# PE's list of blocks as whole numbers, loaded a step ahead, and a third slot for weighed rows

## The chip, the cores and the metric

One core of a Trainium2 chip. The time is that of one execution on the device in microseconds (us), the median of the runs shown. The engines are PE (matrix), DVE (vector), ACT (scalar), POOL (GpSimd, which here issues the gathers) and SP (which here issues the other transfers). "PEq" and "PEldq" in rows are instructions of PE's own queue that use no array: register arithmetic, waits, branches.

## The reference, cut to what matters

A graph network over 3125 nodes and 100000 edges, sorted by target node. Three of its steps are sums over edges:

```python
msg = hw.reshape(N_REL * num_nodes, -1)[edge_type * num_nodes + src] * norm[:, None]
out = jax.ops.segment_sum(msg, dst, num_segments=num_nodes)          # pass "norm", 128 columns
...
alpha = ex / (den[dst] + 1e-16)                                      # passes "att8", two layers
out = jax.ops.segment_sum(h[src] * alpha[:, :, None], dst, num_segments=n)   # 8 heads of 64 columns
```

The other layers, two plain convolutions, a gated mean and a last attention layer of one head, are computed in other stages that the change leaves alone.

## The kernel before

The nodes stand in 25 windows ("blocks") of 128 nodes, the sorted edges in tiles of 128. A tile that touches two windows is visited once for each, so there are 808 visits (V), done in 202 steps (NB) of four (BATCH). A list on the chip tells which window each visit belongs to; it is computed at the start, as the edges are data.

In a pass, in the loops `loop_turns` (L381), each engine works through the 202 steps: four written out, then 33 turns of a loop with six steps written out in each (so that slots modulo 2 and 3 are constants), then a tail. For a step b:

- SP loads the step's target numbers (L561 to L567). POOL gathers four tiles' rows into `rows_g`, one indirect transfer per visit (L646 to L655), 12 slots; a slot is free again when its row is weighed (attention) or summed (norm).
- DVE, in visit b (L1701), makes the transposed one-hots of b (`turn_onehot`, L1646), then weighs batch b−1 (L1704): it joins the looked-up values (L1653), multiplies factors, and makes one-hots and weighed rows (`weigh_onehots` L1661, `weigh_rows` L1678). These have two slots, so DVE first waits (L1672, L1681) until PE has summed all rows of batch b−3 (as b−1 is weighed).
- PE, in visit b (`visit`, L1104), reads one packed word from `step_pack` into a register (`windows_of`, L390), sums batch b−2 (`sum_row`, L1087) and looks up batch b (`look_up`, L1075), row by row in turn. A sum is a float32 matmul of the one-hot with the weighed row into one of two accumulation banks, chosen by the window's lowest bit; an attention row has two halves of 260 columns. Ahead of rows 0 and 2 PE waits for `sums_free` against a register (L1092): the window of the later of the two rows, plus a constant, so that ACT has emptied the bank two windows back.
- ACT copies a finished window out of its bank and clears it (`evict`, L804).

Each word of `step_pack` holds two batches: that of b−2 and that of b. A batch takes 8 bits: the first window as a number of 5 bits, and three single bits, each saying whether the next visit goes on to the next window. So windows are chained by additions (L396 to L398):

```python
found.append((packed >> at_bit) & (2 ** PASS_BITS - 1) if at_bit else packed & (2 ** PASS_BITS - 1))
for k in range(BATCH - 1):
    found.append(found[-1] + ((packed >> (at_bit + PASS_BITS + k)) & 1))
```

These are register instructions in PE's queue, in the same order of issue as the matmuls, each placed where its value is used: for the wait (L1092), for the bank (L1100) and for the look-up's address (L1082). Thresholds of waits that count steps are register sums too (L1080, L1081, L1097). DVE builds the list once at the start (L1348 to L1357).

Of the kernel before, what the change touches and what calls it, by code (L numbers as in the profile page):

```python
# [26 lines left out]
I32 = mybir.dt.int32  # L27
# [28 lines left out]
LOOK_UPS_FIRST = False  # L56
# [15 lines left out]
BATCH_BITS = PASS_BITS + BATCH - 1  # L72
# [3 lines left out]
LN_EPS = 1e-5  # L76
SLOPE = 0.2
# [42 lines left out]
def gnn_kernel(nc, a, out):  # L120
    ctx = ExitStack()
    with ctx:
        def sb(name, shape, dt=F32):
            return ctx.enter_context(nc.sbuf_tensor(name, shape, dt))
# [36 lines left out]
        step_pack = sb("step_pack", [P, NB + 2], I32)  # L161
# [7 lines left out]
        arena = sb("arena", [P, 26400])  # L169
# [32 lines left out]
        rows_w = arena[:, 19856:24016].rearrange("p (s b c) -> p s b c", s=2, b=BATCH)  # L202
        onehot = arena[:, 24016:25040].rearrange("p (s b c) -> p s b c", s=2, b=BATCH)
        onehot_t = arena[:, 25040:25552].bitcast(BF16).rearrange("p (s c) -> p s c", s=2)
        targets_f = arena[:, 25552:26320].bitcast(F16).rearrange("p (s c) -> p s c", s=3)
# [59 lines left out]
        window_f = sb("window_f", [P, VL])  # L265
        group_f = sb("group_f", [P, VL])
# [90 lines left out]
        def later(n, at):  # L357

            return not isinstance(n, int) or n >= at
# [29 lines left out]

        def windows_of(eng, b):  # L390

            packed = eng.value_load(step_pack[0:1, b:b + 1] if isinstance(b, int) else step_pack[0:1, bass.ds(b, 1)],
                                    min_val=0, max_val=2 ** (2 * BATCH_BITS) - 1)
            found = []
            for at_bit in (0, BATCH_BITS):
                found.append((packed >> at_bit) & (2 ** PASS_BITS - 1) if at_bit else packed & (2 ** PASS_BITS - 1))  # L396
                for k in range(BATCH - 1):
                    found.append(found[-1] + ((packed >> (at_bit + PASS_BITS + k)) & 1))  # L398
            windows = [nc.s_assert_within(eng.snap(w), 0, WINDOWS - 1, skip_runtime_bounds_check_because="the packed list holds windows only")
                       for w in found]  # L400
            return windows[:BATCH], windows[BATCH:]
# [463 lines left out]
        def _(pe):  # L865
# [94 lines left out]
            for phase, (kind, what) in enumerate(PHASES):  # L960
# [110 lines left out]
                elif kind == "pass":  # L1071
# [3 lines left out]
                    def look_up(b, s, found, rows):  # L1075

                        for k in rows:
                            if k == 0:
                                if later(b, 2):
                                    pe.wait_ge(sem("joined"), at["joined"] + b - 1)  # L1080
                                pe.wait_ge(sem("onehot_turned"), at["onehot_turned"] + b + 1)  # L1081
                            last = pe.matmul(banks[:, 4 + s, k * n_values:(k + 1) * n_values], onehot_t[:, s, k * P:(k + 1) * P],  # L1082
                                             values[:, bass.ds(found[k], 1), 0:n_values], start=True, stop=True)
                            if k == BATCH - 1:
                                last.then_inc(sem("looked_up"), 1)

                    def sum_row(b, s, r, turn, found, k):  # L1087
                        cols, halves = (D, 1) if what == "norm" else (HALF, 2)
                        bank = nc.s_assert_within(pe.snap((found[k] & 1) << 10), 0, 1024, skip_runtime_bounds_check_because="one bit")
                        if k % 2 == 0:  # L1090

                            pe.wait_ge(sem("sums_free"), found[k + 1] + (at["sums_free"] + 1))  # L1092
                            pe.sem_inc(sem("sum_begun"), 1)
                        if what == "norm" and k == 0:
                            for q in range(BATCH):
                                pe.wait_ge(sem(f"gathered{r * BATCH + q}"), at[f"gathered{r * BATCH + q}"] + turn * 16 + 16)
                        pe.wait_ge(sem("weighted"), at["weighted"] + b * BATCH + k + 1)  # L1097
                        for x in range(halves):
                            row = rows_g[:, r * BATCH + k, 0:D] if what == "norm" else rows_w[:, s, k, x * HALF:(x + 1) * HALF]
                            last = pe.matmul(flat_banks[:, bass.ds(bank + 512 * x, cols)], onehot[:, s, k, :], row,  # L1100
                                             start=False, stop=True, skip_group_check=True)
                        last.then_inc(sem("sum_ready"), 1)

                    def visit(b, s, r, turn):  # L1104
                        two_ago, this = windows_of(pe, b)
                        if not later(b, 2):
                            look_up(b, s, this, range(BATCH))
                            return
                        if LOOK_UPS_FIRST:
                            look_up(b, s, this, range(BATCH))  # L1110
# [5 lines left out]
                    def last_sums(b, s, r, turn):  # L1116
                        for x in range(2):
                            two_ago, _ = windows_of(pe, b + x)
                            for k in range(BATCH):
                                sum_row(b - 2 + x, (s + x) % 2, (b - 2 + x) % 3, (b - 2 + x) // 3, two_ago, k)  # L1120

                    loop_turns(pe, visit, last_sums)
# [39 lines left out]
        def _(dve):  # L1162
# [186 lines left out]
            packed, of_one, step_of = group_f[:, 0:NB + 2], visit_dst[:, 0:NB], visit_type[:, 0:NB]  # L1349
            step(dve.tensor_copy(of_one, by_batch[:, 0:NB, 0]))  # L1350
            for k in range(BATCH - 1):
                tt(step_of, by_batch[:, 0:NB, k + 1], by_batch[:, 0:NB, k], ALU.subtract)
                step(dve.scalar_tensor_tensor(out=of_one, in0=step_of, scalar=float(2 ** (PASS_BITS + k)), in1=of_one, op0=ALU.mult, op1=ALU.add))
            step(dve.memset(packed[:, 0:2], 0.0))
            step(dve.tensor_copy(packed[:, 2:NB + 2], of_one))
            step(dve.scalar_tensor_tensor(out=packed[:, 0:NB], in0=of_one, scalar=float(2 ** BATCH_BITS), in1=packed[:, 0:NB], op0=ALU.mult, op1=ALU.add))
# [88 lines left out]
            for phase, (kind, what) in enumerate(PHASES):  # L1445
# [190 lines left out]
                elif kind == "pass":  # L1636
# [24 lines left out]
                    def weigh_onehots(b, s, r, turn):  # L1661

                        dve.tensor_tensor(rel_hot[:, :, :], iota_rel[:, :, :], of_batch(visit_type, b).unsqueeze(2).to_broadcast([P, BATCH, R]),
                                          ALU.is_equal).then_inc(sem("factor_made"), 1)
                        join_look_up(b, s, R)
                        dve.wait_ge(sem("factor_made"), at["factor_made"] + 2 * b + 1)
                        dve.tensor_tensor(factor[:, :, 0:R], rel_hot[:, :, :], looked_up[:, :, 0:R], ALU.mult).then_inc(sem("factor_made"), 1)
                        dve.wait_ge(sem("factor_made"), at["factor_made"] + 2 * b + 2)
                        dve.tensor_reduce(coef[:, :], factor[:, :, 0:R], AX, ALU.add).then_inc(sem("coef_made"), 1)  # L1669
                        if later(b, 2):  # L1670

                            dve.wait_ge(sem("sum_ready"), at["sum_ready"] + b * BATCH - BATCH)  # L1672
                        dve.wait_ge(sem("coef_made"), at["coef_made"] + b + 1)
                        for k in range(BATCH):
                            dve.tensor_scalar(onehot[:, s, k, :], iota_col[:, :], visit_dst[:, bass.ds(b * BATCH + k, 1)], coef[:, k:k + 1],  # L1675
                                              ALU.is_equal, ALU.mult).then_inc(sem("weighted"), 1)

                    def weigh_rows(b, s, r, turn):  # L1678
                        if later(b, 2):

                            dve.wait_ge(sem("sum_ready"), at["sum_ready"] + b * BATCH - BATCH)  # L1681
                        dve.tensor_tensor(onehot[:, s, :, :], iota_ps.unsqueeze(1).to_broadcast([P, BATCH, P]),  # L1682
# [7 lines left out]
                        dve.tensor_tensor(rows_w[:, s, :, HC:HC + HEADS], factor[:, :, 0:HEADS], factor[:, :, HEADS:2 * HEADS], ALU.max  # L1690
                                          ).then_inc(sem("coef_made"), 1)
                        dve.wait_ge(sem("coef_made"), at["coef_made"] + 2 * b + 2)
                        for k in range(0, BATCH, AT_ONCE):
                            dve.tensor_tensor(rows_w[:, s, k:k + AT_ONCE, 0:HC].rearrange("p b (h c) -> p b h c", h=HEADS),  # L1694
# [69 lines left out]
```

## Time and profile before

| what | us |
|---|---|
| median of three runs | 5517.63 (5505.32 to 5524.84) |
| the profiled execution | 5494.53 |
| its span, first to last instruction | 5492.7 |
| pass "norm", first to last gather | 1266.8 to 2301.7 |
| first attention pass, first to last gather | 2617.1 to 3702.5 |
| second attention pass, first to last gather | 3912.7 to 4998.3 |

The profile is of one execution. Busy time counts instructions that use an engine's data path; register, branch and wait instructions are not busy time and are seen only line by line. A number behind "<-" is what a view holds to have ended an idle time. "issue" means that nothing in the profile released it. PEclk is the granted clock of PE, as a share of full speed.

### The profile page before, as it was taken

What the parts mean: (1) busy time and instruction counts of PE and PEld (TensorE: products, weight loads), DVE (VectorE), ACT (ScalarE), POOL (GpSimd) and SP (SyncE); (2) the same over time, 40 slices, a digit from 0 to 9 for tenths busy, and PEclk for the clock granted to TensorE, in tenths of its full rate; (3) what the DMA queues carried; (4) which work ended last, traced back from release to release, by engine and by line L of the source; (5) the groups of instructions that cost most, each with busy time, mean ns of one, the idle gap of its engine ahead of it and who ended that gap; (6) DMA issues with size and microseconds to landing.
All of it is one profiled execution on the core that took longest, in us unless ns stands there. A gap on an engine that the chain in (4) does not pass through costs nothing.

```text
span 5492.7 us, 100786 instructions
## 1 busy us (share of the span) xinstructions
PE 3892.0 (71%) x18840; PEld 2782.4 (51%) x18841; DVE 3549.0 (65%) x9152; ACT 937.1 (17%) x2494; POOL 2466.8 (45%) x2488
## 2 busy tenths in 40 slices
PE   6555557995555556587777777774777777774788
PEld 3321115864444444375555555554555555553688
DVE  8959995213444444434777777774477777777698
ACT  8702452021000000014000000002100000001554
POOL 0000000005777777500666666660376666672343
PEclk9979999995555555598999999997899999997899
DMA  2001236752332222262777777770577777773233
GB/s 59 2 2 49 91 115 247 283 202 82 77 77 76 76 77 76 57 263 97 223 223 224 224 223 224 224 219 23 160 227 224 224 223 224 224 224 93 93 136 109
DMA packets 329862, 820.44 MB, mean 149 GB/s; under 512 B 67152, under 2 KB 186912, under 8 KB 316961
## 3 DMA queue, kind: packets, MB, share of 16 engines
q0 software_dynamic: 155136, 489.97, 30.2%
q1 hardware_dynamic: 174625, 329.21, 17.9%
q8 instruction: 53, 0.87, 0.1%
q14 instruction: 48, 0.39, 0.0%
HBM read 748.34 MB, written 70.61 MB: 149 GB/s over the span
## 4 chain that ended last, share of the span: by engine, by line
PE 46%; DVE 29%; issue 14%; ACT 5%; DMA 2%; DVEq 2%; POOL 1%; ACTq 0%; SPq 0%; POOLq 0%
PE banks L1100 29%; PE banks L976 7%; DVE arena L1694 7%; DVE looked_up_values L1656 3%; PE banks L954 3%; PE banks L1147 3%; DVE arena L1393 2%; DVE arena L1182 2%; DVE arena L1608 1%; DVE factor L1687 1%; DVE arena L1611 1%; DVE arena L1675 1%; DVE x_cur L1439 1%; ACT arena L700 1%; DVE arena L1690 1%
## 5 line engine op out<-in xcount | busy, mean ns | idle before, releaser
L1100 PE MATMUL banks<-arena 128*128 128x260 f32 (+1 forms) x8080 | 2331.2, 424 | 874.2 <-issue 477.8
L1100 PEld LDWEIGHTS banks<-arena 128*128 128x128 f32 x8080 | 1506.1, 214 | 1494.8 <-issue 1288.2
L653 POOL DMA_INDIRECT arena<-att_table,visit_src x1616 | 1527.7, 945 | 676.7 <-issue 377.3
L653 POOL DMA_INDIRECT arena<-rel_table,visit_rel_row x808 | 768.2, 951 | 1526.2 <-DVEq L1639 1258.5
L1694 DVE TENSOR_TENSOR arena<-arena,banks 128x1024 f32<-128x1024 f32 x808 | 949.8, 1217 | 42.2
L809 ACT ACTIVATE arena<-banks 128x260 f32 (+3 forms) x125 | 40.2, 363 | 3168.7 <-PE banks L1100 3168.7
L1682 DVE TENSOR_TENSOR arena<-banks,visit_dst 128x512 f32<-128x512 f32 x404 | 279.3, 691 | 435.4 <-PE banks L1100 435.3
L1656 DVE TENSOR_REDUCE looked_up_values<-banks 128x64 f32<-128x192 f32 (+1 forms) x606 | 192.2, 317 | 534.2 <-PE banks L1082 534.2
L1082 PE MATMUL banks<-parts,arena 128*128 x2424 | 485.0, 200 | 53.9 <-DVE arena L1651 49.3
L954 PE MATMUL banks<-arena 128*128 128x400 f16 x1184 | 276.8, 342 | 204.0 <-DVE arena L1393 115.5
L1082 PEld LDWEIGHTS banks<-parts,arena 128*128 128x128 bf16 x2424 | 271.6, 112 | 104.7 <-issue 57.7
L1393 DVE TENSOR_SCALAR arena<-iota_c,za 128x400 f16<-128x400 f16 x1184 | 323.6, 313 | 0.0
L954 PEld LDWEIGHTS banks<-arena 128*128 128x128 f16 x1184 | 68.9, 98 | 411.9 <-issue 411.5
L1675 DVE TENSOR_SCALAR arena<-iota_col,visit_dst,coef 128x128 f32<-128x128 f32 x808 | 235.1, 362 | 39.3 <-DVE coef L1669 39.0
L1390 DVE TENSOR_TENSOR arena<-iota,za 128x256 f16<-128x256 f16 x592 | 244.8, 414 | 0.2 <-DVE banks L1382 0.2
L616 POOL TENSOR_TENSOR arena<-uf,arena 128x3200 f32<-128x3200 f32 x25 | 153.5, 6142 | 174.0 <-DMA arena<-target_rows 174.0
L871 PE MATMUL banks<-arena 128*128 128x200 f16 x792 | 163.4, 360 | 86.1 <-ACT arena L705 84.6
L1651 DVE TENSOR_SCALAR arena<-arena,iota_part 128x512 bf16<-128x512 f16 x606 | 214.1, 353 | 10.2 <-DMA arena<-visit_rows 10.2
L1054 PE MATMUL banks<-arena,ones 128*128 128x128 f32 x1250 | 151.1, 283 | 59.4 <-DVE arena L1611 59.4
L742 ACT ACTIVATE arena<-arena,uf 128x128 f32<-128x128 f32 x625 | 185.1, 387 | 18.0 <-DMA arena<-target_rows 14.4
L1054 PEld LDWEIGHTS banks<-arena,ones 128*128 128x128 f32 x1250 | 146.7, 198 | 64.6 <-DVE arena L1611 37.6
L1222 DVE TENSOR_SCALAR arena<-iota_deg,arena 128x200 f16<-128x200 f16 x792 | 177.0, 265 | 0.1
(283 smaller groups left out, 3911.9 us busy)
## 6 DMA issues: line engine op xcount, KB each, us to landing
arena<-c_matrix SPq DMA_DIRECT2D x36, 3200.0 KB, 10.5
arena<-visit_rows SPq DMA_DIRECT2D x606, 128.0 KB, 3.3
arena<-c_matrix SPq DMA_DIRECT2D x28, 1600.0 KB, 6.8
c_matrix<-arena SPq DMA_DIRECT2D x200, 200.0 KB, 1.9
arena<-att_table,visit_src POOLq DMA_INDIRECT x1616, 3.9
rel_table<-arena SPq DMA_DIRECT2D x26, 512.0 KB, 2.7
att_table<-arena SPq DMA_DIRECT2D x52, 256.0 KB, 2.0
arena<-rel_table,visit_rel_row POOLq DMA_INDIRECT x808, 2.5
```

The lines of the kernel that those rows point to most:

```text
L653: pool.indirect_dma_start(rows_g[:, n % ROW_SLOTS, 0:cols], None, table, bass.IndirectOffsetOnAxis(ap=index[:, n:n + 1], axis=0)).then_inc ...
L954: last = pe.matmul(banks[:, bass.ds(bank, 1), 0:C_COLS], lo_hot[:, k, b, :], key_hot[:, k, b, :], start=False, stop=True, skip_group_check ...
L976: last = pe.matmul(banks[:, g % 2, 0:n * P], rows_of[:, h, 0:D], counts[:, 0:n * CW_BLOCK, h, :], start=(h == 0), stop=(what == "mean" and ...
L1054: last = pe.matmul(into, pe_rows, weights[:, :, h, :], start=(h == 0), stop=(j >= LOOP_W and h == WINDOWS - 1))
L1082: last = pe.matmul(banks[:, 4 + s, k * n_values:(k + 1) * n_values], onehot_t[:, s, k * P:(k + 1) * P], values[:, bass.ds(found[k], 1), 0: ...
L1100: last = pe.matmul(flat_banks[:, bass.ds(bank + 512 * x, cols)], onehot[:, s, k, :], row, start=False, stop=True, skip_group_check=True)
L1390: dve.tensor_tensor(lo_hot[:, k, :, :], iota_16[:, :].unsqueeze(1).to_broadcast([P, CB, P]), c_lo[:, bass.ds(n, 1), :].rearrange("p v b -> ...
L1393: last = dve.tensor_scalar(key_hot[:, k, b, :], iota_c[:, :], c_key[:, bass.ds(n, 1), b:b + 1].rearrange("p v b -> p (v b)"), None, ALU.is ...
L1656: dve.tensor_reduce(looked_up[:, :, 0:n_values], banks[:, 4 + s, 0:BATCH * 3 * n_values].rearrange("p (b c v) -> p b v c", b=BATCH, c=3), ...
L1675: dve.tensor_scalar(onehot[:, s, k, :], iota_col[:, :], visit_dst[:, bass.ds(b * BATCH + k, 1)], coef[:, k:k + 1], ALU.is_equal, ALU.mult) ...
L1682: dve.tensor_tensor(onehot[:, s, :, :], iota_ps.unsqueeze(1).to_broadcast([P, BATCH, P]), of_batch(visit_dst, b).unsqueeze(2).to_broadcast ...
L1694: dve.tensor_tensor(rows_w[:, s, k:k + AT_ONCE, 0:HC].rearrange("p b (h c) -> p b h c", h=HEADS), rows_g[:, r * BATCH + k:r * BATCH + k + ...
```

## The change

The packed word now holds one batch, as four whole numbers of 5 bits. PE loads the word of step b+1 in step b, behind row 1 (`AHEAD_ROW`), keeps it for the look-ups of its own step, and for the sums two steps later. At the top of each loop turn, the three words that are then alive are loaded again. A window is cut out by a shift and a mask, the bank by a shift and a mask with 1024 (the bank's distance in columns). One-hots and weighed rows get three slots, so DVE waits for the sums of one batch earlier. The arena grows to hold them, and two scratch rows of the list building move into it.

```diff
-BATCH_BITS = PASS_BITS + BATCH - 1
+BATCH_BITS = PASS_BITS * BATCH
+AHEAD_ROW = 1
-        step_pack = sb("step_pack", [P, NB + 2], I32)
+        step_pack = sb("step_pack", [P, NB], I32)
-        rows_w = arena[:, 19856:24016].rearrange("p (s b c) -> p s b c", s=2, b=BATCH)
-        onehot = arena[:, 24016:25040].rearrange("p (s b c) -> p s b c", s=2, b=BATCH)
+        rows_w = arena[:, 19856:26096].rearrange("p (s b c) -> p s b c", s=3, b=BATCH)
+        onehot = arena[:, 26096:27632].rearrange("p (s b c) -> p s b c", s=3, b=BATCH)
-        window_f = sb("window_f", [P, VL])
+        window_f = arena[:, 26400:26400 + VL]
...
+                    def load_list(b):
+
+                        return pe.value_load(step_pack[0:1, b:b + 1] if isinstance(b, int) else step_pack[0:1, bass.ds(b, 1)],
+                                             min_val=0, max_val=2 ** BATCH_BITS - 1)
+
+                    def window_of(packed, k):
+
+                        found = (packed >> (PASS_BITS * k)) & (2 ** PASS_BITS - 1) if k else packed & (2 ** PASS_BITS - 1)
...
+                    def bank_of(packed, k):
+
+                        found = (packed << (10 - PASS_BITS * k)) & 1024 if PASS_BITS * k <= 10 else (packed >> (PASS_BITS * k - 10)) & 1024
...
-                    def visit(b, s, r, turn):
-                        two_ago, this = windows_of(pe, b)
...
-                        for k in range(BATCH):
-                            sum_row(b - 2, s, (r - 2) % 3, turn - (r < 2), two_ago, k)
-                            if not LOOK_UPS_FIRST:
-                                look_up(b, s, this, (k,))
+                    def visit(b, s, r, turn, two_ago, this, ahead):
+                        following = None
                         for k in range(BATCH):
+                            if two_ago is not None:
+                                if k % 2 == 0:
+
+                                    pe.wait_ge(sem("sums_free"), window_of(two_ago, k + 1) + (at["sums_free"] + 1))
+                                    pe.sem_inc(sem("sum_begun"), 1)
+                                sum_row(b - 2, (r - 2) % 3, turn - (r < 2), k, bank_of(two_ago, k))
+                            if this is not None:
+                                look_up(b, s, k, window_of(this, k))
+                            if ahead is not None and k == AHEAD_ROW:
+                                following = load_list(ahead)
+                        return following
...
+                    lists = [None, None, load_list(0)]
+                    for b in range(4):
+                        lists.append(visit(b, b % 2, b % 3, b // 3, lists[b], lists[b + 2], b + 1 if b < 3 else None))
+                    with pe.Fori(0, (NB - 4) // 6) as i:
+                        lists = [load_list(i * 6 + 2 + k) for k in range(3)]
+                        for k in range(6):
+                            lists.append(visit(i * 6 + 4 + k, k % 2, (k + 4) % 3, i * 2 + (k + 4) // 3, lists[k], lists[k + 2], i * 6 + 5 + k if k < 5 else None))
+                    for b in (NB, NB + 1):
+                        visit(b, b % 2, b % 3, b // 3, load_list(b - 2), None, None)
...
-                        if later(b, 2):
+                        if later(b, 3):
 
-                            dve.wait_ge(sem("sum_ready"), at["sum_ready"] + b * BATCH - BATCH)
+                            dve.wait_ge(sem("sum_ready"), at["sum_ready"] + b * BATCH - 2 * BATCH)
...
-                            dve.tensor_scalar(onehot[:, s, k, :], iota_col[:, :], visit_dst[:, bass.ds(b * BATCH + k, 1)], coef[:, k:k + 1],
+                            dve.tensor_scalar(onehot[:, r, k, :], iota_col[:, :], visit_dst[:, bass.ds(b * BATCH + k, 1)], coef[:, k:k + 1],
```

The wait and the slot change in the same way for the attention passes, and DVE's list building shrinks from ten operations to five.

## Rows read from the trace of the kernel before

**Rows 1.** The page, part 1: busy us (share of the span) xinstructions.

```profile
PE 3892.0 (71%) x18840; PEld 2782.4 (51%) x18841; DVE 3549.0 (65%) x9152; ACT 937.1 (17%) x2494; POOL 2466.8 (45%) x2488
```

**Rows 2.** Line L385, PE's loop branch, in norm and first attention pass (duration, first to last start).

```profile
L385 PEldq COMPARE_BRANCH  x33: 79/218/218, 1314.8 to 2305.1; - x33
...
L385 PEldq COMPARE_BRANCH  x33: 79/218/218, 2670.0 to 3710.7; - x33
```

**Rows 3.** Windows, one of norm and one of attention: engines busy (xinstructions), PEclk, DMA.

```profile
core 0: us, PE busy (x) PEld busy (x) DVE busy (x) ACT busy (x) POOL busy (x), PEclk, DMA share, GB/s
1400.00:2200.00 800.00, 476.18 (x1863) 331.34 (x1862) 330.85 (x1398) 10.61 (x38) 590.30 (x622) 0.50 0.29 76
2700.00:3600.00 900.00, 714.53 (x3321) 516.17 (x3321) 681.31 (x1329) 25.91 (x76) 628.53 (x666) 1.00 0.76 224
```

**Rows 4.** Waits, 2700 to 3600 us: who waited for whom, us in total, times, longest.

```profile
PEld banks L1100 <- issue: 284.7, 332, 1.6
DVE arena L1682 <- PE banks L1100: 182.8, 166, 1.4
...
POOL arena L653 <- DVE arena L1694: 118.8, 166, 1.0
PE banks L1100 <- DVE arena L1694: 33.5, 138, 0.3
```

**Rows 5.** Waits, 1400 to 2200 us.

```profile
DVE looked_up_values L1656 <- PE banks L1082: 411.8, 155, 3.2
PE banks L1100 <- DVE arena L1675: 220.3, 141, 2.0
```

**Rows 6.** Timeline of PE's weight loads at the head of norm: start us, us.

```profile
1270.20 0.10 PEld L1082 LDWEIGHTS banks<-parts,arena 128*128 128x128 bf16 x1 [0.27 <-issue]
1270.53 0.10 PEld L1082 LDWEIGHTS banks<-parts,arena 128*128 128x128 bf16 x1 [0.22 <-issue]
1271.51 0.10 PEld L1082 LDWEIGHTS banks<-parts,arena 128*128 128x128 bf16 x1 [0.88 <-issue]
```

**Rows 7.** PE's queue by line, whole trace: count, duration ns min/median/max, first to last.

```profile
L1092 PEldq ALU_OP  x3636: 32/36/36, 1273.2 to 5012.3; - x192
L1092 PEldq FUSED_REGOPS  x1818: 40/46/77, 1273.5 to 5012.4; - x182
...
L1082 PEldq ALU_OP  x4848: 36/36/36, 1269.2 to 5006.2; - x194
...
L1100 PEldq ALU_OP  x2424: 32/36/36, 1274.0 to 5013.0; - x187
...
L392 PEldq FUSED_REGOPS  x1107: 46/161/178, 1262.4 to 5010.4; - x185
L392 PEldq TENSOR_LOAD <-step_pack x612: 296/301/323, 1262.0 to 5010.0; - x153
```

**Rows 8.** The two thresholds of the look-up's waits, first attention pass.

```profile
L1080 PEldq ALU_OP  x66: 36/36/36, 2639.0 to 3685.7; - x66
...
L1081 PEldq ALU_OP  x198: 32/36/36, 2639.1 to 3707.1; - x198
```

**Rows 9.** Timeline of POOL in norm.

```profile
1806.92 0.95 POOL L653 DMA_INDIRECT arena<-rel_table,visit_rel_row  x1 [0.30 <-issue]
1808.17 0.94 POOL L653 DMA_INDIRECT arena<-rel_table,visit_rel_row  x1 [0.30 <-issue]
```

**Rows 10.** Timeline of PE where the granted clock rises, first attention pass.

```profile
2627.93 2.10 PE L1100 MATMUL banks<-arena 128*128 128x260 f32 x4 [4.63 <-DVE arena L1694]
2629.82 0.25 PE L1082 MATMUL banks<-parts,arena 128*128 x1
2629.89 2.08 PE L1100 MATMUL banks<-arena 128*128 128x260 f32 x4
...
2632.92 1.12 PE L1100 MATMUL banks<-arena 128*128 128x260 f32 x4
...
2633.91 0.47 PE L1100 MATMUL banks<-arena 128*128 128x260 f32 x1
```

**Rows 11.** Line L1360, the first of DVE behind the list building: what it waited for.

```profile
  PE banks L921: 26.9, 1
```

More of the change, by code:

```diff
@@ L55 @@
 AT_ONCE = 2
-LOOK_UPS_FIRST = False
 BATCHES = 2 + -(-(-(-TILES // UNROLL) - 2) // UNROLL) * UNROLL
@@ L166, in gnn_kernel @@
         visit_type = sb("visit_type", [P, VL])
-        arena = sb("arena", [P, 26400])
+        arena = sb("arena", [P, 28912])
         za_all = sb("za", [P, W, D])
@@ L201, in gnn_kernel @@
         rows_g = arena[:, 13520:13520 + ROW_SLOTS * ROW].rearrange("p (s c) -> p s c", c=ROW)
-        rows_w = arena[:, 19856:24016].rearrange("p (s b c) -> p s b c", s=2, b=BATCH)
-        onehot = arena[:, 24016:25040].rearrange("p (s b c) -> p s b c", s=2, b=BATCH)
-        onehot_t = arena[:, 25040:25552].bitcast(BF16).rearrange("p (s c) -> p s c", s=2)
-        targets_f = arena[:, 25552:26320].bitcast(F16).rearrange("p (s c) -> p s c", s=3)
+        rows_w = arena[:, 19856:26096].rearrange("p (s b c) -> p s b c", s=3, b=BATCH)
+        onehot = arena[:, 26096:27632].rearrange("p (s b c) -> p s b c", s=3, b=BATCH)
+        onehot_t = arena[:, 27632:28144].bitcast(BF16).rearrange("p (s c) -> p s c", s=2)
+        targets_f = arena[:, 28144:28912].bitcast(F16).rearrange("p (s c) -> p s c", s=3)
         look_parts = sb("parts", [P, W * 3 * 2 * HEADS], BF16)
@@ L264, in gnn_kernel @@
         step_col = sb("step_col", [P, 4])
-        window_f = sb("window_f", [P, VL])
-        group_f = sb("group_f", [P, VL])
+        window_f = arena[:, 26400:26400 + VL]
+        group_f = arena[:, 27296:27296 + VL]
         reached = w_flat[:, 0:2 * CV].rearrange("p (c v) -> p c v", c=2)
@@ L388, in loop_turns @@
             tail(NB, NB % 2, NB % 3, NB // 3)
[L390 to L401, printed above, removed]
         def loop_batches(eng, body):
@@ L1073, in _ @@
                     flat_banks = banks[:, :, :].rearrange("p k c -> p (k c)")
-                    def look_up(b, s, found, rows):
-                        for k in rows:
-                            if k == 0:
-                                if later(b, 2):
[L1080 to L1085, printed above, removed]
@@ L1087, in sum_row @@
-                    def sum_row(b, s, r, turn, found, k):
+                    def load_list(b):
[3 more added lines that the diff above has]
+                        found = (packed >> (PASS_BITS * k)) & (2 ** PASS_BITS - 1) if k else packed & (2 ** PASS_BITS - 1)
+                        return nc.s_assert_within(pe.snap(found), 0, WINDOWS - 1, skip_runtime_bounds_check_because="the packed list holds windows only")
@@ new lines, in bank_of, with look_up @@
+                    def bank_of(packed, k):
+                        found = (packed << (10 - PASS_BITS * k)) & 1024 if PASS_BITS * k <= 10 else (packed >> (PASS_BITS * k - 10)) & 1024
+                        return nc.s_assert_within(pe.snap(found), 0, 1024, skip_runtime_bounds_check_because="one bit")
+                    def look_up(b, s, k, window):
+                        if k == 0:
+                            if later(b, 2):
+                                pe.wait_ge(sem("joined"), at["joined"] + b - 1)
+                            pe.wait_ge(sem("onehot_turned"), at["onehot_turned"] + b + 1)
+                        last = pe.matmul(banks[:, 4 + s, k * n_values:(k + 1) * n_values], onehot_t[:, s, k * P:(k + 1) * P],
+                                         values[:, bass.ds(window, 1), 0:n_values], start=True, stop=True)
+                        if k == BATCH - 1:
+                            last.then_inc(sem("looked_up"), 1)
@@ L1088, in sum_row @@
+                    def sum_row(b, r, turn, k, bank):
                         cols, halves = (D, 1) if what == "norm" else (HALF, 2)
[L1089 to L1093, printed above, removed]
                         if what == "norm" and k == 0:
@@ L1098, in sum_row @@
                         for x in range(halves):
-                            row = rows_g[:, r * BATCH + k, 0:D] if what == "norm" else rows_w[:, s, k, x * HALF:(x + 1) * HALF]
-                            last = pe.matmul(flat_banks[:, bass.ds(bank + 512 * x, cols)], onehot[:, s, k, :], row,
+                            row = rows_g[:, r * BATCH + k, 0:D] if what == "norm" else rows_w[:, r, k, x * HALF:(x + 1) * HALF]
+                            last = pe.matmul(flat_banks[:, bass.ds(bank + 512 * x, cols)], onehot[:, r, k, :], row,
@@ L1101, in sum_row @@
                                              start=False, stop=True, skip_group_check=True)
                         last.then_inc(sem("sum_ready"), 1)
-                    def visit(b, s, r, turn):
-                        two_ago, this = windows_of(pe, b)
[L1106 to L1110, printed above, removed]
-                        for k in range(BATCH):
-                            sum_row(b - 2, s, (r - 2) % 3, turn - (r < 2), two_ago, k)
-                            if not LOOK_UPS_FIRST:
-                                look_up(b, s, this, (k,))
@@ L1116, in last_sums @@
-                    def last_sums(b, s, r, turn):
-                        for x in range(2):
-                            two_ago, _ = windows_of(pe, b + x)
-                            for k in range(BATCH):
-                                sum_row(b - 2 + x, (s + x) % 2, (b - 2 + x) % 3, (b - 2 + x) // 3, two_ago, k)
-                    loop_turns(pe, visit, last_sums)
+                    def visit(b, s, r, turn, two_ago, this, ahead):
+                        following = None
+                        for k in range(BATCH):
+                            if two_ago is not None:
[8 more added lines that the diff above has]
+                        return following
@@ L1348, in _ @@
             by_batch = window_f[:, :].rearrange("p (b v) -> p b v", v=BATCH)
[L1349 to L1356, printed above, removed]
+            packed = group_f[:, 0:NB]
+            step(dve.tensor_copy(packed, by_batch[:, 0:NB, 0]))
+            for k in range(1, BATCH):
+                step(dve.scalar_tensor_tensor(out=packed, in0=by_batch[:, 0:NB, k], scalar=float(2 ** (PASS_BITS * k)), in1=packed, op0=ALU.mult, op1=ALU.add))
             step(dve.tensor_copy(step_pack[:, :], packed))
```

11 lines of the change are left out of this document (5 added, 6 removed).

## The prediction

> **What bounds the kernel now.** Order of reading: the page, the loop branches, the windows, the waits, then the instructions of PE's own queue line by line. On the page no engine is full: PE 71%, DVE 65% of the span [rows 1]. The change lives in three passes of 202 steps ("norm" once, "att8" twice). Each pass runs 33 turns of six steps, and each turn ends in one branch of PE's queue. Branch to branch a norm turn takes (2305.1 − 1314.8)/32 = 30.95 us and an attention turn (3710.7 − 2670.0)/32 = 32.52 us [rows 2]; the second attention pass repeats the first. That is 5.16 and 5.42 us a step; together the loops hold 33 × (30.95 + 2 × 32.52) = 3168 us.
>
> In an attention stretch of 900 us (166 steps) PE multiplies for 714.5 and DVE works for 681.3, so 4.3 and 4.1 us of each 5.42 [rows 3]. DVE idles 182.8 us waiting for PE's sums, 1.1 us a step; POOL idles 118.8 us waiting for DVE; PE's own longest entry is "issue", with 284.7 us before weight loads and nothing else that released them [rows 4]. Everybody waits for PE, and PE waits for nobody: its queue is busy with register instructions. The 33.5 us that PE's row puts down to DVE L1694 are no real wait: in visit b PE sums batch b−2, which DVE weighed a visit earlier. The norm pass looks alike: DVE idles 411.8 us for PE's look-ups, 2.65 us a step, so the 220.3 us that PE is said to wait for DVE L1675 cannot be the bound [rows 5].
>
> How dear is a register instruction? At the head of the norm pass PE only looks up. Each look-up there needs three of them (shift, mask, address) and starts 0.33 us after the one before; where the load of the list stands between, it starts 0.98 us after [rows 6]. So one costs about 0.10 us, and a load with its check 0.65 us. The record of one lasts only 36 ns [rows 7]; by the durations the sum below would be 0.2 us a turn (22 × 0.036 less, 2 × 0.30 of load more) or 13 us over the attention passes, by the spacing it is 1.2 us a turn. I take the spacing, since that is what the next instruction feels. The Trainium skill (Perfetto Trace Analysis, Sequencer-only Instruction) says that only the execution of such an instruction is profiled and its wait and push are not; the trace agrees, 36 ns against 0.10 us.
>
> **The change part by part, for one turn.**
>
> *Decoding for the wait on sums_free.* Before: 3636 + 1818 instructions at L1092 over 606 steps, nine a step [rows 7], because windows were chained from bits. After: a whole number needs shift, mask and add, twice a step, so six. But rows 1 and 3 of a batch are decoded for its look-ups two steps earlier, from the same loaded word. Does the program keep such a value? The rows show that it does with another one: the "joined" threshold of a step (b−1) equals the "onehot_turned" threshold of two steps earlier (b+1). L1081 is made anew in all 198 steps of a pass's loop, L1080 in only 66, two of each six [rows 8]. So I expect two adds in four steps of six and six instructions in the first two: 4 × 7 + 2 × 3 = 34 fewer, −3.4 us.
>
> *The bank.* Before, one mask per row at L1100 (2424 over 606 steps, four a step [rows 7]), as the window was at hand. Now it is cut from the word: shift and mask, without the shift where it is by 0 (row 2). 6 × 3 = 18 more, +1.8 us.
>
> *Look-ups.* Eight plain instructions a step at L1082 [rows 7]; the first row's number now begins at bit 0 and loses its shift: 6 fewer, −0.6 us. The fused address instructions lose an add or a shift; those that do more last some 0.01 to 0.02 us longer, eight a step: −0.5 to −0.9 us at most, 0 at least; I take −0.5.
>
> *Loads.* Six a turn before. After: three at the turn's top and five ahead (after row 1; the sixth step loads none), eight. 1107 − 612 = 495 address instructions show that five of six loads also need one of those [rows 7]: two more loads cost 2 × (0.65 + 0.10) = +1.5 us. From the nearest rows this is bounded by 0.30 (the load alone) and 0.98 each [rows 6, 7], so 0.6 to 2.0. Moving a load from the step's start to behind row 1 costs nothing: it delays rows 2 and 3 instead of 0 and 1, in a queue that is serial anyway, and two attention rows at full clock need 2 us of multiplying per half step of 2.7 [rows 10]. No DMA moves, and SP's and POOL's queues keep their order. Outside the loops six loads a pass stay six.
>
> Sum: −3.4 + 1.8 − 0.6 − 0.5 + 1.5 = **−1.2 us a turn**, between −0.6 (loads dearer, addresses no shorter) and −1.5.
>
> *Third slots.* DVE no longer waits for the sums of the batch before last, 1.1 us a step. I cost this at 0 on the path: DVE's 4.1 us lie beside PE's 5.4. If PE's step came under 4.3 us, DVE would be late next. Bound: below 0 by nothing, as PE's wait on DVE is not real; above 0 by nothing, as a wait only goes.
>
> *List building.* DVE does five steps where it did ten, 2 us less, while it waits 26.9 us for PE's L921 anyway [rows 11]: 0. The larger arena and the moved scratch move no instruction: 0.
>
> *What is late next.* POOL issues gathers 1.25 us apart, 0.94 busy and 0.30 between, when nothing holds it [rows 9]. Four a step make 30.0 us a turn. In the attention passes 32.5 − 1.2 = 31.3 us stays above that. The norm turn would be 29.75: POOL stops it at 30.0, so −0.95; I take −0.9, as PE must also wait for the last landing now and then.
>
> In all: 33 × (2 × −1.2 − 0.9) = **−109 us**. The profiled execution took 5494.53 us, span 5492.7; it becomes 5386. The median of the runs is 5517.63, 23 us above, so the forecast for the median is **5409 us**, −2.0%. A difference under 0.3% (17 us; the three runs lie 20 apart) could not be told from none.
>
> **Rivals.**
>
> *Values are not kept (slower).* If each window is decoded afresh where it is used, the first two steps' sum holds for all six: (−3 + 3 − 1) × 0.1 × 6 = −0.6, fused −0.5, loads +1.5: +0.4 us a turn, the place being the turn's top where three loads stand in a row. Norm's turn also goes up. 99 × 0.4 = +40 us: 5557. It decides once fewer than some 10 register instructions a turn fall away. For it: nothing yet in the trace keeps a field of a loaded word for two steps. Against: rows 8 show just this keeping for a threshold. 8%.
>
> *The clock falls (slower).* The turn's top gets 1.5 us more without a matmul. The norm pass ran with a granted clock of 0.50, the 1.2 GHz level, all through, the attention passes at 1.00, 2.4 GHz [rows 3]. At the lower level one attention row takes 1.96 us instead of 0.99 [rows 10], so a step 7.8 us, 2.4 more than now. One such step a turn is +160 − 109: 5568; from 45 of 404 steps on the gain is gone. For it: PE's utilisation in these passes is not full, and norm shows that a pass can stay low. Against: gaps of a microsecond in every step leave it at 1.00 now, and the mean share of multiplying rises. 5%. The Trainium skill (TensorE: Matmul & The Clock Gate, Part 1) calls the low level the default, which activity lifts; by that rule longer gaps speak against this change, and the attention rows do not show it happening.
>
> *Uneven steps.* After the change the first step of a turn is some 7.5 us, the others 5.0 to 3.9. DVE and POOL, at 4.1 and 5.0, cannot follow the short ones. POOL may run 12 rows ahead, which evens most of it out. If it did not, attention turns would gain half, −0.6, and norm −0.6: 33 × −1.8 = −59: 5459. 13%.
>
> *The loads ahead hide nothing* is already in the sum: a load holds up the queue for 0.65 us wherever it stands, as its check right behind it needs the word. If a load ahead did pass beside the multiplying, eight times 0.30 us a turn [rows 7] would go too, and POOL's 30.0 would stop all three passes: 33 × (2 × −2.5 − 0.95) = −196, 5321. Against: 612 of the fused instructions at L392 are such checks, one per load [rows 7]. 2%.
>
> **How the numbers follow.** Forecast 72%, uneven steps 13%, values not kept 8%, clock 5%, hidden loads 2%. Low end: −1.5 a turn and norm at 30.0 give −130, 5387, less 10 for the spread of runs: 5377. High end: the uneven case at 5459 plus 10: 5470. That holds the two first cases, 85% less their edges. Faster by over 0.3%: 0.84; within: 0.05 (a weaker "not kept"); slower: 0.11.
>
> **What would show it.** PE's loop branches 31.3 us apart in the attention passes, 30.05 in norm. On the line of the wait for sums_free 99 × (4 × 2 + 2 × 6) = 1980 instructions in the loops instead of 99 × 54 = 5346, if values are kept; 3564 if not. Loads 810 instead of 612. DVE's wait for sums before the one-hots gone; POOL in norm without gaps beyond 0.30. Wrong, if the attention turn is not shorter, if PE's granted clock there is under 1.00, or if PE waits for gathers in attention.

## The result: nearly twice the forecast gain, and POOL's floor reached in all three passes

The median went from 5517.9 to 5319.15 us, a ratio of 0.9643 (0.9622 to 0.9663), −3.6% where −2.0% was forecast. It lies 58 us under the low end of the range. The profiled execution took 5317.48 us, its span is 5315.7. In the comparisons of the experiments the kernel before took 5500.23 to 5511.28 us in the median, so up to some 18 of the 199 us between the medians belong to its executions here and not to the change; the turns below are free of that.

The page of the changed kernel, part 1, beside [rows 1]:

```profile
PE 3873.4 (73%) x18840; PEld 2822.3 (53%) x18841; DVE 3556.4 (67%) x9146; ACT 937.0 (18%) x2494; POOL 2469.3 (46%) x2488
```

The work is the same but for six instructions of DVE (9152 before): building the list takes five operations where it took eleven, one more than the ten counted ahead of the result. The page says only that the span is shorter. The loop branches of PE say where. Line L1118 of the changed kernel, norm and first attention pass, against [rows 2]:

```profile
L1118 PEldq COMPARE_BRANCH  x33: 76/208/208, 1312.1 to 2274.9; - x33
...
L1118 PEldq COMPARE_BRANCH  x33: 76/208/208, 2640.8 to 3602.5; - x33
```

A norm turn takes (2274.9 − 1312.1)/32 = 30.09 us, 0.86 less, as forecast (−0.9). An attention turn takes (3602.5 − 2640.8)/32 = 30.05, and 30.05 again in the second pass: 2.47 less, where 1.2 was forecast. The loops give 33 × (0.86 + 2 × 2.47) = 191 us. The two spans differ by 177: from the last loop branch of the second attention pass to the end the profile before took 486 us and this one 497. In the profiles of the experiments, which leave the stages there alone, it took 489 to 502, so this part moves from execution to execution.

Who waits, 2700 to 3600 us of the changed kernel, against [rows 4] (who for whom, us, times, longest):

```profile
PEld banks L1096 <- issue: 190.1, 205, 2.7
...
DVE looked_up_values L1653 <- PE banks L1083: 108.9, 123, 4.0
POOL arena L640 <- DVE arena L1691: 44.5, 146, 0.3
...
DVE factor L1684 <- DMA arena<-att_table,visit_src: 26.5, 44, 1.4
```

DVE's wait for sums ahead of its one-hots (182.8 us) is gone, as the third slot intends; of what is left of its waits 108.9 us are for look-ups and 26.5 for gathered rows. POOL's wait for DVE shrank from 118.8 us with a longest of 1.0 to 44.5 with a longest of 0.3, and 0.3 is no more than the pause that POOL makes between any two gathers [rows 9]. So POOL hardly waits any more. Its line in the two passes (duration ns, first to last start):

```profile
L640 POOL DMA_INDIRECT arena<-rel_table,visit_rel_row x808: 940/945/1294, 1266.8 to 2279.1; - x162
...
L640 POOL DMA_INDIRECT arena<-att_table,visit_src x808: 942/947/1191, 2590.4 to 3600.6; - x162
```

(3600.6 − 2590.4)/807 = 1.252 us from gather to gather in attention, and (2279.1 − 1266.8)/807 = 1.254 in norm. Twenty-four of them are 30.0 us, a turn. The floor that the prediction gave to norm alone holds all three passes.

PE's queue in the changed kernel, line by line, against [rows 7] (list load, wait on sums_free, bank, look-up; count, duration ns):

```profile
L1064 PEldq TENSOR_LOAD <-step_pack x810: 296/302/337, 1262.1 to 4821.6; - x162
...
L1106 PEldq ALU_OP  x2028: 36/36/36, 1272.9 to 4824.3; - x185
...
L1096 PEldq ALU_OP  x3636: 32/36/36, 1273.7 to 4824.9; - x192
...
L1083 PEldq ALU_OP  x4242: 32/36/36, 1269.2 to 4817.9; - x193
```

On the wait's line 1980 of the 2028 stand in the loops, the very count forecast for values that are kept. Loads are 810, as forecast. Look-ups have 4848 − 4242 = 606 fewer, one a step, as forecast. The bank has 3636 − 2424 = 1212 more, two a step, and three were forecast. That is the first error.

An attention turn's list, by the time from the start of one instruction to the start of the next, averaged over 30 turns of the first attention pass of each trace (in the second pass the parts differ from these by at most 0.05):

| part of PE's list | before, us | after, us | difference | forecast |
|---|---|---|---|---|
| decoding for the wait on sums_free | 5.54 | 1.99 | −3.55 | −3.4 |
| bank, plain instructions | 2.37 | 3.54 | +1.17 | +1.8 |
| look-ups, plain instructions | 4.73 | 4.08 | −0.65 | −0.6 |
| fused address instructions of sums and look-ups | 9.86 | 9.07 | −0.79 | −0.5 |
| list loads with check and address | 4.50 | 5.96 | +1.45 | +1.5 |
| thresholds, semaphores, branch | 5.53 | 5.42 | −0.10 | 0 |
| sum | 32.52 | 30.05 | −2.47 | −1.2 |

The list of an attention turn is as long as the turn, without a long wait in it: PE's queue and POOL both stand at 30.0. Whether this is two bounds side by side or one that sets the pace of the other, the trace can't tell. The experiments can.

The granted clock did not stay at 1.00, on which the forecast counted. Three windows of the first attention pass, the first over a turn's top (engines busy, PEclk, DMA share, GB/s), and PE's matmuls there:

```profile
3000.00:3010.00 10.00, 7.60 (x26) 5.57 (x25) 6.94 (x12) 1.36 (x4) 7.56 (x9) 0.70 0.84 251
3010.00:3020.00 10.00, 9.77 (x49) 7.40 (x47) 7.83 (x16) 0.00 (x0) 7.57 (x9) 0.96 0.83 231
3020.00:3030.00 10.00, 9.18 (x48) 6.95 (x46) 9.32 (x21) 0.00 (x0) 7.56 (x9) 1.00 0.83 250
```

```profile
3000.99 1.12 PE L1096 MATMUL banks<-arena 128*128 128x260 f32 x4
3001.95 0.19 PE L1083 MATMUL banks<-parts,arena 128*128 x1
3004.53 2.10 PE L1096 MATMUL banks<-arena 128*128 128x260 f32 x4 [2.40 <-issue]
3006.42 0.25 PE L1083 MATMUL banks<-parts,arena 128*128 x1
3006.50 2.08 PE L1096 MATMUL banks<-arena 128*128 128x260 f32 x4
```

While the queue loads three words, PE has no matmul for 2.40 us; the next rows take 2.10 us in place of 1.12, the lower level of 1.2 GHz, and two windows on the clock is at 2.4 GHz again. It happened in 19 of the 32 turns between the first pass's branches and in 18 of the second's; before, in none. The Trainium skill (TensorE: Matmul & The Clock Gate, Part 1) has activity lift a low default level; these rows agree. It costs almost nothing: a row is four matmuls in the trace, and turns with five to seven slow ones take 29.96 to 30.10 us, like those without (29.96 to 30.12); only the one turn in each pass with thirteen takes 30.96 and 30.98. The stretch shown is of such a turn, the dearest of its pass.

### The profile page after: what moved, and what is told of

Its sections match the earlier page's. It is cut to its first block, busy times and chain, and to the rows that moved or that the text cites. A ratio compares the mean times of both kernels' runs of the same rounds, so it can differ in the third digit from the quotient of the medians.

```text
span 5315.7 us, 98718 instructions
## 1 busy us (share of the span) xinstructions
PE 3873.4 (73%) x18840; PEld 2822.3 (53%) x18841; DVE 3556.4 (67%) x9146; ACT 937.0 (18%) x2494; POOL 2469.3 (46%) x2488
## 4 chain that ended last, share of the span: by engine, by line
PE 48%; DVE 25%; issue 14%; ACT 5%; DMA 3%; POOL 2%; DVEq 1%; ACTq 1%; SPq 0%; POOLq 0%
PE banks L1096 29%; PE banks L963 8%; DVE arena L1691 5%; PE banks L941 3%; PE banks L1148 3%; DVE looked_up_values L1653 2%; POOL arena L640 2%; DVE arena L1183 2%; DVE arena L1390 2%; DVE arena L1672 2%; DVE arena L1605 2%; DVE x_cur L1436 1%; DVE arena L1608 1%; ACT arena L687 1%; ACT arena L692 1%
## 5 line engine op out<-in xcount | busy, mean ns | idle before, releaser
L1096 PEld LDWEIGHTS banks<-arena 128*128 128x128 f32 x8080 | 1545.1, 219 | 1261.3 <-issue 995.1
L1083 PEld LDWEIGHTS banks<-parts,arena 128*128 128x128 bf16 x2424 | 283.9, 117 | 110.6 <-issue 58.8
```

## The experiments

The theory: PE's list and POOL's gathers are two bounds of the attention passes that happen to meet at 30.0 us a turn; norm is POOL's alone; slots, the place of a load and uneven steps are worth next to nothing. The rivals: one of the two is not a bound; the slots carry the extra gain; loads ahead are hidden, the case to which the prediction gave 5321 us and 2%, and which the time fits to 2 us.

**PE's list shorter.** Eighteen steps per loop turn of PE:

```diff
-with pe.Fori(0, (NB - 4) // 6) as i:
-    lists = [load_list(i * 6 + 2 + k) for k in range(3)]
-    for k in range(6):
+with pe.Fori(0, (NB - 4) // 18) as i:
+    lists = [load_list(i * 18 + 2 + k) for k in range(3)]
+    for k in range(18):
...
```

> The changed kernel with 18 steps written out per loop turn of PE in place of six (11 turns); the other engines keep their loops. For each six steps PE's list then has 6.67 loads in place of 8, 7.3 fewer plain register instructions and a third of the loop's branch: -0.99 - 0.71 - 0.33 = -2.0 us, from 30.0 to 28.0 in attention and from 28.5 (without its waits) to 26.4 in norm. Theory (POOL's gathers, 24 x 1.25 = 30.0 us, hold all three passes of the changed kernel, and PE's list only just reaches as far): six steps still take 30.0 us, the time stays at 5319, at most 10 less, ratio to before 0.962 to 0.964. Rival (PE's list alone sets the attention passes): -2.0 x 66 = -132, 5187, ratio 0.940.

Measured: 5318.7 us, ratio 0.9665 (0.9645 to 0.9685). Six steps take 30.02 us in attention and 30.14 in norm. The list lost 2 us for each six steps and the time did not move: POOL is a bound. (The ratio lies over the 0.962 to 0.964 expected because the kernel before took 5500.73 in this comparison; the time is the 5319 expected.) The waits of 2700 to 3400 us show it from DVE's side:

```profile
DVE factor L1684 <- DMA arena<-att_table,visit_src: 95.5, 122, 1.6
...
DVE looked_up_values L1653 <- PE banks L1083: 15.6, 17, 3.0
```

DVE now waits for gathered rows (95.5 us in 700) and hardly for PE any more.

**POOL's floor lower.** The gather of every fourth visit left out after the first three steps:

```diff
 for n in range(V):
+    if n >= ROW_SLOTS and n % BATCH == BATCH - 1:
+        continue
```

> The changed kernel with the gather of every fourth visit left out after the first three steps (its rows are those of an earlier step): POOL's floor falls from 30.0 to 22.5 us a turn. Theory (both PE's list, 30.0, and POOL, 30.0, hold attention; POOL alone holds norm, where PE's list takes 28.5): attention stays at 30.0 us a turn, norm falls to 28.5, -1.6 x 33 = -53, 5266, ratio 0.954. Rival (POOL alone holds attention, and PE's list is shorter than it looks): attention falls too, by over 1 us a turn, under 5200.

Measured: 5251.74 us, ratio 0.9542 (0.9522 to 0.9562). PE's branches, norm and first attention pass:

```profile
L1120 PEldq COMPARE_BRANCH  x33: 76/208/208, 1311.7 to 2222.6; - x33
...
L1120 PEldq COMPARE_BRANCH  x33: 76/208/208, 2583.6 to 3546.3; - x33
```

Norm fell to (2222.6 − 1311.7)/32 = 28.47 us a turn, which is PE's list there without its waits for gathers (at the line of that wait the changed kernel spends 3.0 us of a norm turn, this run 1.3 and the kernel before 1.4). Attention stayed at 30.08. So PE's list is a bound of attention too, and norm's list became as much shorter (30.95 − 28.47 = 2.48) as attention's; it was POOL that let only 0.86 of it show.

**Both.** The two edits together:

> Both edits of the two runs before: every fourth gather left out and 18 steps per turn of PE. Theory (two bounds that stand side by side): now both are eased, attention falls to 28.0 us for six steps and norm to 26.4 to 26.6: -(2.0 x 66 + 3.5 x 33) = -248, 5071, ratio 0.919. Rival (a third bound at 30, DVE or the transfers, whose share of time was 0.84): attention stays above 29.5, 5200 or more.

Measured: 5066.31 us, ratio 0.9208 (0.9188 to 0.9228). Branches of norm and the first attention pass, now eleven turns of 18 steps:

```profile
L1120 PEldq COMPARE_BRANCH  x11: 76/208/208, 1365.7 to 2164.4; - x11
...
L1120 PEldq COMPARE_BRANCH  x11: 76/208/217, 2580.8 to 3422.1; - x11
```

For six steps that is (3422.1 − 2580.8)/30 = 28.04 us in attention and 26.62 in norm, as worked out. Either edit alone gave nothing in attention, both give 2.0 us a turn: two bounds at the same height.

**Values not kept.** The windows for the wait decoded in a form that the look-ups don't share:

```diff
+def window_again(packed, k):
+    found = ((packed >> (PASS_BITS * k)) + 32) & (2 ** PASS_BITS - 1)
...
-pe.wait_ge(sem("sums_free"), window_of(two_ago, k + 1) + (at["sums_free"] + 1))
+pe.wait_ge(sem("sums_free"), window_again(two_ago, k + 1) + (at["sums_free"] + 1))
```

> The changed kernel, but the windows for the wait on sums_free are decoded in another form (32 is added before the mask), so that no value of the look-ups two steps earlier can be used: 36 instructions a turn on that line in place of 20, all else the same. Theory (a register instruction costs about 0.10 us of PE's list, and PE's list and POOL both stand at 30.0 in attention): attention 31.6 us a turn, norm 30.1 (28.5 + 1.6, just POOL's floor): +1.6 x 66 = +106, 5425, ratio 0.983. Rival (POOL alone holds attention and PE's list has slack): no change, 5319. Rival (the recorded 36 ns are the cost): +0.6 x 66 = +38, 5357.

Measured: 5436.87 us, ratio 0.988 (0.9859 to 0.9901); attention turns of 31.91 and 31.87 us, norm 30.27. The wait's line:

```profile
L1111 PEldq ALU_OP  x3228: 32/36/36, 1274.3 to 4949.1; - x190
L1111 PEldq FUSED_REGOPS  x408: 60/82/83, 1287.4 to 4948.9; - x136
```

3636 instructions over 606 steps, six a step, in place of 20 a turn. In the list the line went from 1.99 to 3.70 us a turn, 0.107 us for each of the 16; the turn grew by 1.84. By the recorded 36 ns it would have been 0.6. The rule that prices the list by spacing holds, and keeping these windows carries 66 × 1.84 + 33 × 0.18 = 127 us of the gain by the turns, 118 by the medians (5436.87 and 5319.15). The run does not take all keeping away: in the last four steps of a turn the line has three plain instructions for each wait where a shift, two additions and a mask stand in the program, so the shift is still that of the look-ups; in the first two steps one of the three is fused.

**The slots alone**, in the kernel before (one-hots and weighed rows in three slots, the arena as in the change, the list as it was):

```diff
-dve.wait_ge(sem("sum_ready"), at["sum_ready"] + b * BATCH - BATCH)
+dve.wait_ge(sem("sum_ready"), at["sum_ready"] + b * BATCH - 2 * BATCH)
...
```

> The kernel before with the third slots for one-hots and weighed rows and the larger arena alone; the list stays as it was. Theory (DVE stands beside PE's list, so its wait for sums costs nothing): PE's turns stay at 30.95 and 32.52 us, the time does not change, ratio 0.998 to 1.002. Rival (the slots carry part of the 199 us): DVE no longer idles 1.1 us a step, and if a tenth of that came out, 202 x 2 x 0.11 = 44 us would go, ratio 0.992.

Measured: 5505.13 us beside 5500.23 for the kernel before in the same comparison, ratio 1.0005 (0.9996 to 1.0014). The waits of 2700 to 3600 us, against [rows 4]:

```profile
PEld banks L1100 <- issue: 284.9, 332, 1.6
DVE looked_up_values L1656 <- PE banks L1082: 183.8, 167, 1.4
```

DVE's 182.8 us of waiting for sums became 183.8 us of waiting for look-ups: the same idleness, one wait further on. A wait of an engine that is not the bound moves and gives nothing back.

**The list alone**, with two slots as before:

```diff
-dve.wait_ge(sem("sum_ready"), at["sum_ready"] + b * BATCH - 2 * BATCH)
+dve.wait_ge(sem("sum_ready"), at["sum_ready"] + b * BATCH - BATCH)
...
```

> The changed kernel with two slots as before; the list alone is changed. Theory (slots priced at 0): attention 30.05 us a turn, 5319, ratio 0.966. Rival (the slots are what lets DVE and POOL run ahead of PE's uneven steps, 6.6 us at the turn's top and 4.5 to 5.0 after): with two slots the weighing and so the release of gather slots comes later, POOL waits, and with its gathers at the floor what it loses is not won back: up to 0.6 us a turn, +60, 5379, ratio 0.977.

Measured: 5329.69 us, ratio 0.9687 (0.9673 to 0.97), attention turns of 30.16 and 30.21. The list alone brings all but about 0.13 us a turn, 66 × 0.13 = 9 us, which lies between the two expectations and nearer the first. The waits of 2700 to 3600 us:

```profile
DVE arena L1679 <- PE banks L1096: 121.6, 122, 3.6
...
POOL arena L640 <- DVE arena L1691: 32.3, 106, 0.3
```

DVE waits for sums again, up to 3.6 us at a time, and POOL still no longer than its pause: the 12 gather slots even out what the steps are uneven by. The ratio's interval and that of the whole change (up to 0.9663) do not touch, but they come from separate comparisons. In the same comparison stands the run with the load behind row 3, which has three slots: 5313.66 us, ratio up to 0.9669, which does not touch it either. So the slots are worth something once the list is short; the size, 9 us by the turns of the profiled execution (the fastest of its five) or 16 by the medians, is not settled.

**One load more** at the turn's top, its value unused:

```diff
+load_list(i * 6 + 2)
 lists = [load_list(i * 6 + 2 + k) for k in range(3)]
```

> The changed kernel with one more load of a list word at the top of each turn of PE's loop, its value unused: nine loads a turn in place of eight. Theory (a load with its check takes 0.65 us of the list and its address 0.10, and PE's list is at the bound in attention): attention +0.75, 30.8 us a turn, norm +0 (28.5 + 0.75 stays under POOL's 30.0): +50, 5369, ratio 0.975. Rival (a load passes beside the multiplying): under +0.3 a turn, at most +20, ratio 0.970 or less.

Measured: 5365.92 us, ratio 0.9753 (0.974 to 0.9767). Loads and branches of the first attention pass:

```profile
L1064 PEldq TENSOR_LOAD <-step_pack x909: 295/302/324, 1262.2 to 4872.4; - x182
```

```profile
L1118 PEldq COMPARE_BRANCH  x33: 76/208/208, 2642.2 to 3628.7; - x33
```

(3628.7 − 2642.2)/32 = 30.83 us, +0.78 for one load (0.82 in the second pass), where 0.75 was priced. Norm stays at 30.12, under POOL's cover.

**The load ahead moved** behind row 3:

```diff
-AHEAD_ROW = 1
+AHEAD_ROW = 3
```

> The changed kernel with the load of the next word behind row 3 in place of row 1. Theory (the list is serial, so where a load stands costs nothing): 5319, ratio 0.965 to 0.968. Rival (loaded ahead at row 1, the word's way is hidden, and at row 3 it is not): five loads a turn come out, up to 5 x 0.30 = 1.5 us a turn, +99, ratio 0.985.

Measured: 5313.66 us, ratio 0.9655 (0.9642 to 0.9669), attention turns of 30.06. With the run before, this ends the rival of the hidden loads: a load costs its 0.75 us wherever it stands. That its forecast of 5321 us met the time is chance, or rather one half of it: it too let POOL's 30.0 stop all three passes, only it reached that with a saving that isn't there.

**What POOL's floor is made of.** Eighteen steps a turn, and each gather after the first three steps for 64 rows in place of 128:

```diff
-pool.indirect_dma_start(rows_g[:, n % ROW_SLOTS, 0:cols], None, table,
-                        bass.IndirectOffsetOnAxis(ap=index[:, n:n + 1], axis=0)
+pool.indirect_dma_start(rows_g[0:P if n < ROW_SLOTS else P // 2, n % ROW_SLOTS, 0:cols], None, table,
+                        bass.IndirectOffsetOnAxis(ap=index[0:P if n < ROW_SLOTS else P // 2, n:n + 1], axis=0)
```

> The kernel of 18 steps per turn of PE, with each gather after the first three steps fetching 64 rows in place of 128 (the other half of the rows is that of an earlier step). It asks what POOL's 1.25 us per gather are made of. Theory (mostly by the row: POOL writes a transfer's descriptors one by one): a gather takes 0.7 to 0.9 us, POOL's floor falls under 22 us for six steps, and PE's list holds again: 28.0 in attention, 26.6 in norm, the time of the run with both edits, 5066, ratio 0.921. Rival (mostly by the instruction): gathers stay near 1.2 us apart and the time near 5319, ratio 0.96 or more.

Measured: 5218.22 us, ratio 0.9466 (0.9446 to 0.9485); six steps take 29.02 to 29.08 us in all three passes. The theory of this run fell. POOL's timeline in attention, to be read beside [rows 9]:

```profile
3008.01 0.90 POOL L640 DMA_INDIRECT arena<-att_table,visit_src  x1 [0.31 <-issue]
3009.21 0.90 POOL L640 DMA_INDIRECT arena<-att_table,visit_src  x1 [0.30 <-issue]
3010.42 0.90 POOL L640 DMA_INDIRECT arena<-att_table,visit_src  x1 [0.31 <-issue]
```

Half the rows take 1.205 us in place of 1.25; the price hangs on the instruction. 24 × 1.205 = 28.9 us is over PE's 28.0, and all three passes stand there: the floor moved by 1.1 us, and the turns by 1.0. This also answers a rival that leaving out gathers could not, as it leaves out their transfers too: that the transfers are the floor. From 2700 to 3400 us the mean busy share of the DMA engines fell from 0.82 (18 steps, whole gathers) to 0.52, and the turns still stand at 24 times the spacing of the gathers. No version here that gathers every row beats the changed kernel clearly. In attention the next step would need fewer gathers and a shorter list together; fewer gathers alone give norm's 1.6 us a turn.

## Why the prediction was wrong, step by step

**What bounds the kernel: right.** PE's queue was the bound of all three passes before, and register instructions cost their spacing, 0.10 us. The run without kept values measured that price, and the slots alone showed DVE's waiting to be idle time of no worth.

**The sum of one turn: wrong in size.** This is the step that failed. It gave −1.2 us, and the list became 2.47 shorter. Of the 1.27 between them, 0.63 are the bank: "shift and mask, without the shift where it is by 0 (row 2)", three more instructions a step. The trace has two more, +1.17 us where +1.8 was forecast. Row 3's bank needs a shift by 5, and that is the shift with which row 1's window is cut; the list has one instruction there, as it has for row 2, and two for rows 0 and 1. That the shift is shared is read from this count and the code; no run undoes it. The prediction used the keeping of values for the wait and forgot it for the bank. 0.29 are the fused addresses, taken at −0.5 within a stated bound of −0.9 (measured −0.79), 0.15 the decoding, and 0.20 the other lines, all to the same side.

**The range: wrong by its own bounds.** Its low end used −1.5 a turn. But the bounds that the same part gives to single terms, −0.9 for the addresses and +0.6 for the loads, sum with the rest to −3.4 + 1.8 − 0.6 − 0.9 + 0.6 = −2.5, and POOL's floor would then have made 5321 of it, 2 us from the result. The terms were bounded and the bounds not added.

**Keeping values: right**, to the instruction (1980 in the loops). **Loads: right**, 1.45 of 1.5, and 0.78 for one more. **Place of the load: right.** **List building and arena:** the list building lost six operations and not five, and nothing of it shows; the first gather of norm starts at 1266.8 us in both traces.

**What is late next: half right.** POOL's 30.0 us stopped norm as forecast, 0.86 for 0.9. That attention would stay above it was a consequence of the wrong sum.

**Third slots at 0: right for the kernel before** (1.0005, 0.9996 to 1.0014); beside the shorter list they are worth some 9 to 16 us, where the prediction's bound was nothing.

**The rivals.** Values not kept, priced at +0.4 a turn against before, would in fact have been 31.89 − 32.52 = −0.6, for the same mis-sized terms: its 5557 lies 120 us from the 5436.87 of that run, the forecast 90 from its own. The clock did fall, which the prediction named as a sign of being wrong, in 37 of 64 turns; its price of 2.4 us a step was not paid. That price took a whole step of four rows as slow, and in 35 of the 37 turns five to seven matmuls were, less than two rows; the two turns with thirteen were 0.9 us longer. That PE makes up for the few slow rows in the steps behind, as its matmuls fill 4.3 us of a step [rows 3], is argued and not tried. Uneven steps came (6.6 us over the turn's top where 7.5 was forecast, then 5.0, 4.8 and three of about 4.5) and POOL's slots evened them out.

## What to carry to other kernels

Price an instruction queue by the spacing of its instructions, and then write out the new list once for every row, looking for values that any two lines share: sharing counted for the line one has in mind and forgotten for the next was the largest error here. When each term has bounds, add them up before the range is written. And when an engine that is not the bound stands within a tenth of it, as POOL did at 30.0 of 32.5 us, the gain of a change ends there, whatever its size: test with each of the two eased alone and with both.

## What the runs showed of the hardware

A plain register instruction of PE's queue is recorded at 36 ns and takes 0.10 us of the queue; one more load of a list word, with its check and address, took 0.78 to 0.82 us a turn, as long as the queue was the bound.

A gather of 128 rows occupies POOL for 1.25 us, with rows of 128 columns in norm as with those of attention, and one of 64 rows for 1.205. If the rest is linear, some 1.16 us are the instruction's own, an estimate from these two numbers. The Trainium skill (DMA: Bandwidth & Descriptors, Anatomy of one DMA) says that many descriptors can be emitted before their cost shows; the two numbers agree, as 64 rows fewer save 0.045 us.

The granted clock of PE can fall for a few microseconds behind a gap of 2.40 us without a matmul and come back within the same turn, 37 times in 64 turns; only two of these turns were longer for it, by 0.9 us each. In the kernel before, with gaps of 1.24 to 1.39 us at most in a turn, it fell in none of 64.
